# Four chained transformer blocks: keys and values of layer 1's cross-attention in block 0, own value buffer, smaller scratch

**Profile.** One profiled execution on the slowest core, in us unless ns is written; L12 is line 12 of the kernel. 1 busy time (PEld: TensorE's weight loads), 2 busy tenths in 40 slices (PEclk: granted clock), 3 DMA queues, 4 the chain that ended last, 5 costly groups with the idle time before them and its releaser, 6 DMA issues.

```text
span 321.3 us, 14169 instructions; the slowest of 8 cores (315.8 to 321.3 us)
## 1 busy us (share of the span) xinstructions
PE 295.2 (92%) x5988; PEld 224.5 (70%) x5988; DVE 217.2 (68%) x646; ACT 234.1 (73%) x570; POOL 134.3 (42%) x167
## 2 busy tenths in 40 slices
PE   2999999999998998999998978999899989889996
PEld 1598888887776767777776556787576666556786
DVE  2444667888676486557747583578889999997521
ACT  2568846867886699988998665798696666566792
POOL 6600000362686536226337972461060696445100
PEclk9999999999999999989999999999999999999999
DMA  7997120220000000000000100000000000000001
GB/s 149 306 327 244 50 49 4 57 75 20 20 19 21 12 21 2 13 6 27 6 12 23 33 18 5 18 10 9 14 18 3 29 18 29 4 21 21 3 18 49
DMA packets 9398, 14.37 MB, mean 45 GB/s; under 512 B 2140, under 2 KB 7032, under 8 KB 9336
## 3 DMA queue, kind: packets, MB, share of 16 engines
q1 hardware_dynamic: 9336, 13.47, 14.1%
HBM read 9.78 MB, written 0.54 MB: 32 GB/s over the span
## 4 chain that ended last, share of the span: by engine, by line
PE 62%; DVE 16%; ACT 13%; issue 3%; POOL 3%; DMA 2%; SPq 0%; DVEq 0%; ACTq 0%; POOLq 0%
PE pair L932 11%; PE pair L909 10%; PE pair L1029 6%; PE pair L961 6%; DVE mx L1235 5%; PE pair L1036 5%; PE pair L1002 4%; ACT wide L1159 3%; PE pair L1050 3%; PE pair L943 3%; PE pair L1111 2%; PE pair L1046 2%; ACT wide L1650 2%; PE pair L1688 1%; DMA early<-in_early_dram 1%
## 5 line engine op out<-in xcount | busy, mean ns | idle before, releaser
L1235 DVE TENSOR_REDUCE mx<-pair 128x16 f32<-128x1024 f32 x48 | 56.4, 1217 | 12.3 <-PE pair L961 8.3
L1209 POOL TENSOR_SCALAR wide<-qT,early 128x256 f32<-128x256 f32 x48 | 44.1, 928 | 23.3 <-ACT qT L1060 16.2
L1152 ACT ACTIVATE wide<-pair 128x1024 f32<-128x1024 f32 x40 | 39.6, 1020 | 11.4 <-PE pair L1014 11.3
L1220 POOL TENSOR_SCALAR km<-kT,early 128x256 f32<-128x256 f32 x24 | 22.0, 930 | 59.1 <-DVE kT L1182 27.2
L1121 ACT ACTIVATE xn<-pair,table 128x64 f32<-128x64 f32 x112 | 36.0, 410 | 9.6 <-PE pair L1111 9.5
L1286 DVE TENSOR_TENSOR early<-pair,early 128x256 f32<-128x256 f32 x40 | 16.8, 421 | 25.8 <-PE pair L924 10.6
L961 PE MATMUL pair<-km,qT 32*64 32x256 f32 x768 | 27.7, 386 | 3.6 <-ACT rstd L1082 1.1
L1029 PEld LDWEIGHTS pair<-wide,vb 128*32 128x32 f32 x1536 | 24.2, 112 | 8.9 <-issue 4.2
L1029 PE MATMUL pair<-wide,vb 128*32 128x64 f32 x1536 | 28.4, 224 | 2.0 <-issue 1.3
L1093 DVE TENSOR_SCALAR wide<-early,mv,rstd 128x128 f32<-128x128 f32 x56 | 19.8, 442 | 12.6 <-ACT rstd L1084 12.4
L1101 POOL TENSOR_SCALAR wide<-early,mv,rstd 128x128 f32<-128x128 f32 x24 | 19.4, 815 | 20.9 <-ACT rstd L1084 20.9
(11 more groups left out here) (163 smaller groups left out, 657.5 us busy)
## 6 DMA issues: line engine op xcount, KB each, us to landing
layer<-in_layer_dram SPq DMA_DIRECT2D x3, 896.0 KB, 16.9
layer<-in_layer_dram SPq DMA_DIRECT2D x3, 512.0 KB, 17.5
wide<-qT SPq DMA_DIRECT2D x48, 32.0 KB, 1.9
early<-in_early_dram SPq DMA_DIRECT2D x3, 384.0 KB, 8.8
wide<-probs_by_expert SPq DMA_DIRECT2D x4, 256.0 KB, 3.1
km<-kT SPq DMA_DIRECT2D x24, 32.0 KB, 2.0
km<-kTx SPq DMA_DIRECT2D x24, 32.0 KB, 1.8
early<-in_early_dram SPq DMA_DIRECT2D x1, 578.0 KB, 10.6
```

Of the source, the lines that this page charges most:

```text
L1152: act.activation(G.sT[:, c * 1024:(c + 1) * 1024], two_banks(name)[:], ACT.Exp, scale=SCALE)\
L1209: pool.tensor_scalar(G.qm[:, j, :], G.qT[:], konst[:, K_OWN + j:K_OWN + j + 1], None, ALU.mult)\
L1220: pool.tensor_scalar(G.km[:, j, :], G.keys_of[tag[1]][:], konst[:, K_OWN + j:K_OWN + j + 1], None, ALU.mult)\
L1235: dve.tensor_reduce(G.mx[:, 0, 2 * c:2 * c + 2, :].rearrange("q r g -> q (r g)"), two_banks(name)[:].rearrange("q (g k) -> q g k", k=S), A ...
```

**Timings so far.**

- time, median of 3 runs: 322.77 us (322.15 to 356.33)
- profiled execution: 323.07 us, span 321.3 us on its slowest core (others 315.8 to 318.9)
- busy share: PE 92%, ACT 73%, PEld 70%, DVE 68%, POOL 42%
- chain that ended last: PE 62%, DVE 16%, ACT 13%, issue 3%, POOL 3%, DMA 2%
- DMA in 8 to 16 and 16 to 24 us: 306 and 328 GB/s, busy share 0.99

**Task.**

```python
x = block0(x, cond, ctx)        # attention to ctx, router, 3 experts, gate
for L in (1, 2, 3):             # 16 heads of 8
    x = x + attn(q, k, v of norm(x))                 # self
    c = layer_norm(ctx) if L == 2 else ctx
    x = x + attn(q of norm(x), k and v of c)         # cross; rotary q, k in L == 3
    x = x + fc2(gelu(fc1(norm(x))))
```

**Change tried.** The cross weights of layer 1 become a load of their own, `kv1`, placed ahead of `h1`, `h2`, `h0` and `fold e`, which block 0 needs; `L1a` loses them. Cross values get the buffer `vbx`, zeroed by a piece of its own. `wide` shrinks from 16 to 12 rows, and what lay there overlaps or moves (to `km` and `oT`). Pieces for cross keys and values lose their order behind self-attention, layer 2's norm of ctx may start after block 0, and PLACES is new for all pieces.

```diff
-    "k1x": "271 284 390 366",
-    "v1x": "310 328 497 415",
+    "k1x": "22 24 388 112",
+    "v1x": "387 25 469 440",
-    "kT3x": "992 941 1008 1095",
+    "kT3x": "974 836 924 1106",
...
+_early("kv1", ("kv1", 2 * D))
 _early("h1", ("fold v", D), ("h1", NH0))
...
+        w1["kv"] = early("kv1").rearrange("p (c d) -> p c d", d=D)
...
-                self.vb = own("vb", [128, 2, GB // 2, HP // 2, 3 * PV])
+                self.values_of = {"s": own("vb", [128, 2, GB // 2, HP // 2, 3 * PV]), "x": own("vbx", [128, 2, GB // 2, HP // 2, 3 * PV])}
...
-                self.wide = own("wide", [128, 16, T])
-                self.sT = self.wide[:, 8:16, :].rearrange("k c t -> k (c t)")
-                self.hid, self.qm = self.wide[:, 0:6, :], self.wide[:, 4:8, :]
-                self.tmp = self.wide[:, 8:12, :]
-                self.sq = self.wide[:, 12, :]
-                self.prob = [self.wide[:, i, :] for i in (6, 7, 13)]
+                self.wide = own("wide", [128, 12, T])
+                self.sT = self.wide[:, 4:12, :].rearrange("k c t -> k (c t)")
+                self.hid0, self.hid, self.qm = self.wide[:, 0:6, :], self.wide[:, 8:12, :], self.wide[:, 0:4, :]
+                self.tmp0, self.tmp, self.sq = self.wide[:, 6:10, :], self.wide[:, 7, :], self.wide[:, 10, :]
+                self.prob = [self.km[:, 2, :], self.km[:, 3, :], self.oT[:]]
...
+            def pool_zero_values(pool, which):
+
+                pool.memset(G.values_of[which][:], 0.0).then_inc(*tick("pool", ("values zeroed", n, which)))
...
-                keys(G, c, L, 1, ["s" + s, ctx_piece], ctx_src, ctx_ready, bias("ck") if bias else 0.0)
-                values(G, c, L, 1, ["mix" + s, ctx_piece], ctx_src, ctx_ready)
+                last_mix = [f"mix{L - 1}x"] if L > 1 else []
+                keys(G, c, L, 1, [*(last_mix if L == 3 else []), ctx_piece], ctx_src, ctx_ready, bias("ck") if bias else 0.0)
+                values(G, c, L, 1, [*last_mix, ctx_piece], ctx_src, ctx_ready)
...
-                    norm(G, "2c", ["mix" + c, (0, "load " + IN_LOAD[f"ctx{n}"])], done("mm", (n, c, "o")), None, None, G.cn, 1, first=[f"ctx{n}"])
+                    norm(G, "2c", ["x0", (0, "load " + IN_LOAD[f"ctx{n}"])], done("x", n, "0"), None, None, G.cn, 1, first=[f"ctx{n}"])
```

More of the change, by code:

```diff
@@ L40 @@
     "load x0": "0",
[L41 to L134, removed]
@@ L373 @@
-    "x3": "1176 1181 1183 1186",
-    "store": "1185 1188 1187 1189",
+    "zero": "1 2 79 48",
+    "load konst": "3",
+    "fold k p": "4",
+    "load cT0": "5",
+    "load x1": "6",
+    "st0": "7 26 47 63",
+    "fold k": "8",
+    "load kv1": "9",
+    "load h1": "10",
+    "k0": "11 18 55 64",
+    "rstd0": "12 27 57 69",
+    "load x2": "13",
+    "load h2": "14",
+    "ap0": "15 28 60 74",
+    "load h0": "16",
+    "blank": "17",
+    "load fold e": "19",
+    "kT0": "20 31 62 70",
+    "nT0": "21 32 68 75",
@@ new lines @@
+    "k1x": "22 24 388 112",
+    "load x3": "23",
+    "v1x": "387 25 469 440",
+    "xn0": "29 40 71 76",
+    "s0": "30 45 91 87",
+    "load L1a": "33",
+    "sub0": "34 58 93 95",
+    "zvs": "35 159 46 298",
+    "exp0": "36 65 115 96",
+    "fold v p0": "37",
+    "probs0": "38 77 121 111",
+    "fold v p1": "39",
+    "load mask": "41",
+    "kT1x": "120 42 401 122",
+    "turn0": "43 86 125 124",
+    "silu cond": "44",
+    "fold v": "49",
+    "pd0": "50 94 134 127",
+    "pairs": "51",
@@ new lines @@
+    "route p": "52",
+    "load mask cols": "53",
+    "tab0 p": "54",
+    "evid0": "56 97 144 145",
+    "tab0": "59",
+    "fold e p0": "61",
+    "fold e p1": "66",
+    "ev0": "67 100 147 154",
+    "fold e": "72",
+    "lg0": "73 104 152 170",
+    "load L1b": "78",
+    "h1": "80 105 190 164",
+    "route": "81",
+    "h0": "82 106 176 172",
+    "rsub0": "83 117 169 179",
+    "load L2a": "84",
+    "rexp0": "85 126 175 181",
+    "load L2b": "88",
+    "half": "89",
+    "route0": "90 137 210 182",
@@ new lines @@
+    "h3": "92 131 250 199",
+    "tr0": "98 151 226 186",
+    "load L3a": "99",
+    "pre0": "101 139 194 196",
+    "passed p": "102",
+    "pre1": "103 123 207 185",
+    "silu1": "107 141 216 188",
+    "pre3": "108 142 253 206",
+    "silu0": "109 146 218 202",
+    "passed": "110",
+    "pr0": "113 171 228 195",
+    "h2": "114 133 221 214",
+    "zvx": "116 140 443 156",
+    "picks": "118",
+    "load L3b": "119",
+    "pre2": "128 153 227 225",
+    "silu2": "129 161 257 235",
+    "e0": "130 183 262 239",
@@ new lines @@
+    "tab1 p": "132",
+    "silu3": "135 157 265 234",
+    "e1": "136 178 273 240",
+    "spread0": "138 189 261 209",
+    "r0": "143 193 269 246",
+    "r1": "148 198 284 249",
+    "e2": "149 197 278 241",
+    "g0": "150 155 252 236",
+    "vb1x": "399 158 481 449",
+    "r2": "160 203 289 251",
+    "tanh0": "162 184 271 244",
+    "gate0": "163 192 282 254",
+    "gt0": "165 205 294 259",
+    "tab1": "166",
+    "bk0": "167 213 309 264",
+    "rows2 p": "168",
+    "x0": "173 215 311 279",
@@ new lines @@
+    "st1a": "174 217 315 280",
+    "rows2": "177",
+    "rstd1a": "180 224 320 285",
+    "ap1a": "187 230 324 291",
+    "nT1a": "191 243 334 296",
+    "xn1a": "200 247 340 299",
+    "k1s": "201 255 352 303",
+    "kT1s": "204 258 359 313",
+    "q1s": "208 256 363 312",
+    "qT1s": "211 267 376 327",
+    "kp1s": "212 260 382 331",
+    "km1s": "219 270 374 321",
+    "mask": "220",
+    "st2c": "222 366 336 339",
+    "zq": "223 245 351 272",
+    "v1s": "229 293 346 329",
+    "sa1s": "231 288 390 337",
@@ new lines @@
+    "qm1s": "232 287 410 353",
+    "s1s": "233 292 391 338",
+    "qp1s": "237 268 405 348",
+    "max01s": "238 300 406 345",
+    "vb1s": "242 304 371 355",
+    "max11s": "248 295 396 350",
+    "parts1s": "263 302 409 360",
+    "tp1s": "266 314 417 364",
+    "sT1s": "274 319 432 380",
+    "tops1s": "275 317 428 375",
+    "km1x": "276 335 521 392",
+    "less1s": "277 323 434 383",
+    "rstd2c": "281 452 450 377",
+    "tab2 p": "283",
+    "exp01s": "286 328 436 394",
+    "exp11s": "290 330 439 389",
@@ new lines @@
+    "mix1s": "297 343 448 395",
+    "tab2": "301",
+    "kp1x": "316 305 498 344",
+    "rec1s": "306 347 460 402",
+    "rows0 p": "307",
+    "oT1s": "308 357 465 407",
+    "rows0": "310",
+    "p1s": "318 358 466 415",
+    "gt1s": "322 362 468 418",
+    "bk1s": "325 368 470 421",
+    "x1s": "326 370 473 422",
+    "st1b": "332 372 477 423",
+    "rstd1b": "333 378 483 429",
+    "ap2c": "341 514 528 424",
+    "ap1b": "342 384 485 438",
+    "nT1b": "349 397 493 447",
+    "xn1b": "354 411 500 455",
@@ new lines @@
+    "nT2c": "356 562 686 550",
+    "q1x": "361 416 512 457",
+    "xn2c": "365 580 692 563",
+    "qT1x": "367 420 515 462",
+    "sa1x": "369 426 523 471",
+    "s1x": "373 427 524 474",
+    "sm1x": "379 430 526 476",
+    "max11x": "381 435 529 480",
+    "b1x": "385 441 572 511",
+    "max01x": "386 431 530 488",
+    "parts1x": "393 442 532 492",
+    "rows1 p": "398",
+    "qm1x": "400 433 535 484",
+    "qp1x": "403 453 519 464",
+    "tp1x": "404 444 538 494",
+    "tops1x": "408 459 541 496",
@@ new lines @@
+    "sT1x": "412 458 540 503",
+    "less1x": "413 461 542 506",
+    "rows1": "414",
+    "exp01x": "419 475 553 508",
+    "exp11x": "425 467 549 522",
+    "mix1x": "437 479 557 534",
+    "rec1x": "445 487 566 543",
+    "oT1x": "446 490 571 544",
+    "p1x": "451 491 575 546",
+    "x1x": "454 501 577 548",
+    "st1m": "456 502 578 551",
+    "rstd1m": "463 504 585 560",
+    "ap1m": "472 507 588 561",
+    "nT1m": "478 513 596 564",
+    "xn1m": "482 516 599 573",
+    "f01m": "486 527 604 582",
@@ new lines @@
+    "f11m": "489 531 605 586",
+    "h01m": "495 537 610 589",
+    "k2x": "497 633 770 668",
+    "h11m": "499 539 612 591",
+    "kT2x": "505 641 786 699",
+    "y1m": "509 545 626 603",
+    "gt1m": "510 547 636 606",
+    "bk1": "517 555 640 607",
+    "v2x": "518 709 862 816",
+    "x1": "520 556 646 611",
+    "st2a": "525 558 649 615",
+    "rstd2a": "533 565 652 619",
+    "ap2a": "536 567 661 629",
+    "nT2a": "552 568 665 634",
+    "xn2a": "554 574 678 635",
+    "k2s": "559 587 679 642",
@@ new lines @@
+    "kT2s": "569 592 690 651",
+    "q2s": "570 608 685 657",
+    "km2s": "576 620 710 660",
+    "kp2s": "579 601 715 669",
+    "tab3 p": "581",
+    "tab3": "583",
+    "qT2s": "584 617 693 659",
+    "sa2s": "590 627 724 671",
+    "s2s": "593 628 725 673",
+    "max02s": "594 638 729 674",
+    "v2s": "595 625 728 663",
+    "max12s": "597 637 732 676",
+    "qp2s": "598 621 719 684",
+    "vb2s": "600 632 743 667",
+    "vb2x": "602 712 868 833",
+    "parts2s": "609 643 741 691",
+    "tp2s": "613 644 746 695",
@@ new lines @@
+    "tops2s": "614 647 750 700",
+    "qm2s": "616 622 723 694",
+    "sT2s": "618 650 753 697",
+    "less2s": "623 653 755 701",
+    "exp12s": "624 656 758 707",
+    "exp02s": "630 666 760 705",
+    "kp2x": "631 704 801 751",
+    "mix2s": "639 677 777 720",
```

(240 more changed lines are left out.)

275 lines of the change are left out of this document (19 added, 256 removed).

**Estimate beforehand.** TensorE, busy for 295.2 of 321.3 us, was taken to bound the kernel. From 322.8 us, less 1.2 (opening), plus 0.4 (new load), less 3 (freer late order), came 319.0 us, 8 times in 10 between 314.0 and 324.0 us.

**Effect.** Run time went up by 1.4%.

| | before | after |
|---|---|---|
| time, median of 4 runs | 322.46 us | 326.16 us |
| ratio after / before, without the execution of 356.33 us | | 1.0136 (95% interval 1.011 to 1.0162) |
| mean span of a core (8 and 32 spans) | 317.8 us | 322.4 us |
| TensorE idle, mean of the 8 cores' profiles | 25.0 us | 30.3 us |
| of it put down to "issue" | 2.3 us | 5.9 us |

The two medians as they stand are 1.1% apart. A core's span is the time from its first instruction to its last.

What follows compares the result with a forecast made beforehand.

Steps and rivals of the forecast that it cites:

- the rival: In the experiments, not the prediction: the new order's waits for ScalarE and VectorE cost the time; no chance given.
- TensorE bounds the kernel, and only its idle time can be won: Whole kernel: TensorE busy for 295.2 of 321.3 us, no matmul taken away, so at most 26.1 us idle to win.
- Three products moved into the opening win 1.2 us there: Block 0: keys of groups 0 and 1, values of group 1, 2.0 us together, fill waits and stalls; 1.2 us won.
- the load ahead of block 0's weights costs 0.4 us: Opening: the new load of 131 KB at 306 GB/s makes each of block 0's weights 0.4 us later, costing up to that.
- The freer order wins 3 us of the idle time between 120 and 290 us: Late layers: the freer order was expected to win some 3 us of 13.9 us of TensorE's idle time.
- The three stretches: TensorE's late idle time between 120 and 290 us: 6.1, 3.9 and 3.9 us.
- The strongest way to the other side: Late layers: new order with folded scratch makes TensorE wait a third longer, 4.6 us, giving 326.6 us; no chance given.
- Extra zeroing on GpSimd costs nothing: GpSimd, busy for 42%, takes the extra zeroing at no cost.

**Why the prediction was wrong.**

The prediction was 319.0 us, with a range of 314.0 to 324.0 us; measured were 326.16 us, where the kernel before took 322.46 us.

**The main cause.** TensorE runs out of instructions more often in the new order. It gets them in pages of 256: 1,536 instructions fewer take away 6 of the 48 transfers of instructions. In its head mixes and score tiles, where every small matmul has its own weight load, a page is used up in about 3 us (an estimate from 160 instructions in 1.89 us), while no two page transfers of a core start less than 3.3 us apart in the two kernels, and the engine stops in mid-piece, for up to 1.9 us at a time. These stops took 2.3 us of a core before and 5.9 us after, 3.6 us of the 4.6 us by which the mean span of a core (first to last instruction) grew. 90 of the 91 stops in the two kernels stand at the same place of every 256 instructions. With the buffers, the scratch and the load of the change kept but the old order put back, the stops fell to 2.2 us and the span to 317.2 us, that of the kernel before. With 64 of some 160 instructions of every head mix taken out of both kernels, at a nearly unchanged 1.0 us for its value part, the stops nearly vanished and the kernels stood 0.9 us apart.

TensorE's waits for ScalarE grew as well, by 3.2 us, and are the rival. The runs tell the two apart, as means in us, the kernel after less the kernel before in the same form (spans of all executions that compare, waits of one execution each):

| form of both kernels | span | stops for instructions | waits for ScalarE |
|---|---|---|---|
| as they are | +4.6 | +3.6 | +3.2 |
| the order of before in both | 0.0 | -0.1 | -0.5 |
| fewer instructions in every head mix | +0.9 | -0.1 | +3.4 |
| shifted by half a page | -2.0 | -2.1 | +3.3 |
| shifted by 48 instructions (after: two cores) | +2.4 | +2.4 | +2.7 |

The span follows the stops to within 1.0 us, while the new order's longer waits for ScalarE are there whether it is slower or faster.

**Why the order has more of them** is in large part a matter of where the page edges fall. Shifting all of TensorE's instructions by half a page gave the kernel after 2.5 us of such stops and the kernel before 4.6 us, and the kernel after was then 2.0 us the shorter; that shift also held the start back, by some 12 us in both (first matmul at 17.1 and 17.2 us, as means of the cores, against 5.1 us without it). A shift by 48 instructions, without that delay, took an estimated 3 to 4 us off the kernel after on the two cores that could be compared, and 0.2 us off the kernel before.

Point by point:

- *TensorE bounds the kernel, and only its idle time can be won.* Right, and it is where the loss lies: its idle time grew from 25.0 to 30.3 us, as a mean of the cores, while its busy time fell by 0.8 us.
- *Three products moved into the opening win 1.2 us there, and the load ahead of block 0's weights costs 0.4 us.* The gain was not there. TensorE's mean idle time in the first 20 us went from 6.5 to 6.3 us, and from 20 to 72 us from 0 to 1.1 us. Four products ran there and not three: the keys of group 3 went in at 32 us. The new load costs nothing by itself in its late place. At its early place no run took it alone; the two loads behind it landed 0.6 and 0.4 us later than before (on one core of each kernel), about the 0.4 us of the prediction, and the idle time of the first 20 us did not grow.
- *The freer order wins 3 us of the idle time between 120 and 290 us.* This is the step that failed. It was an expectation without a row: no wait was named that the new order would end, and no term stood for waits that it would add, the stops for instructions above all (3.6 us more). The three stretches kept their idle time, 12.8 and 12.9 us as means. TensorE's waits for VectorE did fall there, from 5.0 to 2.9 us, but the stops for instructions rose from 1.7 to 3.3 us and the waits for ScalarE from 3.6 to 5.2 us. The time from 20 to 120 us and behind 290 us lost another 3.2 and 2.1 us.
- *The strongest way to the other side: waits in the late layers a third longer, 326.6 us, since hidden units and attention weights share rows.* The size was nearly that measured, the mechanism was not: with the shared rows in the old order the time was that of before.
- *Extra zeroing on GpSimd costs nothing.* Borne out, since the kernel with it and the old order lost nothing (317.2 us, as the kernel before).

What the prediction passed over stood in the profile before: 3% of "issue" in the chain of waits, and on TensorE the stops of 1.2 us inside a head mix. It stood in the kernel's text too: the timetable counts TensorE's instructions (`STEPS`) and passes two edges of 256 (`FETCH_STEPS`) no closer than 3.6 us (`FETCH_TIME`); in the traces of the two kernels the closest page transfers start 3.3 us apart. With every piece reordered, the stops could become more or fewer, and the range had to hold that.

What stays open: the last 0.9 us of the gap, why both kernels gained more from fewer instructions than their stops (4.8 and some 9 us), and how much of the stops the order would have as a mean over all places of the page edges; two shifts are too few for that.

**What to carry to other kernels.**

Where TensorE works on small matmuls with a weight load each (160 instructions in 1.89 us here), idle time put down to "issue" that begins inside a piece can be a supply of instructions; whether it stands at one place of every 256 instructions tells. Here 90 of 91 stops did, and a schedule that counts only work and semaphores doesn't see it. Count the instructions of such stretches as well as their time, and make them fewer first: matmuls of 128 columns in place of 64 took 1.01 us a value part in place of 1.03 us with half the instructions (in a test that left out the values of two sequences in four, so that it could merge them). When a reordering moves the time by 1 or 2%, shift the stream by some tens of instructions before the order itself is judged.

**What the runs showed of the hardware that was not expected.**

- A stop for instructions ended 2.2 to 3.1 us after its page's transfer began, though the transfer itself took 0.9 to 1.7 us (91 stops on the 16 cores of both kernels).
- Waits that hold at once are not free on TensorE: 48 instructions of them stand 0.11 us apart in the trace, and 128 instructions of waits on the first load, as far apart, held the first matmul back to some 17 us.
- The shift by 48 instructions, which changes no data and no dependence, moved the two comparable cores of one kernel by an estimated 3 to 4 us and the other kernel by 0.2 us.
